# A three-layer decoder on eight cores: 32 constant matmuls put among the stages of TensorE, and both stage tables in a new order

## What was changed

Twenty matmuls of 256 half precision columns (stage `busy`) are placed in LAYER_1 around the Jacobi steps of group 0, and twelve in the first pair of layer 2; they read constants, and the bank that they write is written anew before it is read. Before the first data arrive, TensorE runs ten more of 512 columns on a tile that VectorE fills with ones. LAYER_1 stands in another order, and the short list of layer 2 is replaced by a written table, LAYER_2. The three products of a projection are ordered by part and no longer by column block, and the low part is waited for only ahead of the third. VectorE makes the low part of the first weight tile. xT and W_ba have a semaphore each, pack16, z of group 0 and w_kc_q are loaded earlier.

```diff
 LAYER_1 = """
...
+conv.0.6.1 conv.0.6.2 conv.0.6.3 tap.0.5 pj.0.5.1 conv.0.7.1 busy.0.0 pj.0.6.0 busy.0.1 split.8 conv.0.7.2 silu.0.1
...
+krs.0 pj.1.0.0 tap.1.0 decay.0.0 pj.1.0.1 decay.0.1 ssq.0 conv.1.0.2 pj.1.1.0 busy.0.2 conv.1.0.3 kht.0 conv.1.1.1
+pj.1.1.1 busy.0.3 tap.1.1 kk.0 conv.1.1.2 pj.1.2.0 split.10 busy.0.4 tap.1.2 pj.1.2.1 jac.0.0 conv.1.1.3 split.11
+busy.0.5 busy.0.6 kdec.0 jac.0.1 conv.1.2.1 busy.0.7 busy.0.8 jac.0.2 busy.0.9 jac.0.3 at.0 pj.1.3.0 split.12
+busy.0.10 jac.0.4 pre.1 split.13 conv.1.2.2 pj.1.3.1 jac.0.5 split.14 busy.0.11 conv.1.2.3 busy.0.12 tap.1.3 jac.0.6
+busy.0.13 split.15 jac.0.7 pj.1.4.0 conv.1.3.1 jac.0.8 mask.0.1 busy.0.14 conv.1.3.2 conv.1.3.3 pj.1.4.1 jac.0.9
+tap.1.4 busy.0.15 conv.1.4.1 jac.0.10 pj.1.5.0 conv.1.4.2 jac.0.11 pj.1.5.1 silu.1.0 conv.1.4.3 jac.0.12 conv.1.5.1
+tap.1.5 jac.0.13 pj.1.6.0 silu.1.1 split.16 jac.0.14 conv.1.5.2 conv.1.5.3 pj.1.6.1 busy.0.16 expand.0 split.17
+busy.0.17 conv.1.6.1 pj.1.7.0 tap.1.6 turn.0 conv.1.6.2 split.18 pj.1.7.1 mask.0.2 lev_y.0.0 tap.1.7 conv.1.6.3
+split.19 busy.0.18 lev_t.0.0 conv.1.7.1 conv.1.7.2 busy.0.19 z.0.0 plus_one.0 split.20 silu.1.2 conv.1.7.3 lev_y.0.1
...
+LAYER_2 = """
+A.0 rope.0.0 sign.0.0 B.0.0 rope.0.1 rope.0.2 split_q.2 sign.0.1 B.0.1 sign.0.2 B.0.2 A.1 C.0 rope.1.0 split_k.2
+B.1.0 D.0 rope.1.1 B.1.1 busy.0.0 scale.0 A.2 B.1.2 busy.0.1 busy.0.2 busy.0.3 busy.0.4 busy.0.5 split_q.3 busy.0.6
+E.0 rope.1.2 busy.0.7 sign.1.0 busy.0.8 split_o.0 B.2.0 busy.0.9 busy.0.10 F.0 rope.2.0 busy.0.11 split_q.4 C.1
...
+        def low_made(eng, n):
+
+            eng.wait_ge(*((g_wl, n) if n else (d_wl, 1)))
...
                 sp.dma_start(xT, a["xT"]).then_inc(l_xT, 16)
-                sp.dma_start(wba, a["W_ba"]).then_inc(l_xT, 16)
+                sp.dma_start(wba, a["W_ba"]).then_inc(l_wba, 16)
                 load_qkv(0, 0)
                 sp.dma_start(e.packs["pack32"], a["pack32"]).then_inc(l_32, 16)
                 load_qkv(0, 1)
+                sp.dma_start(e.packs["pack16"], a["pack16"]).then_inc(l_16, 16)
                 load_qkv(0, 2)
-                sp.dma_start(e.packs["pack16"], a["pack16"]).then_inc(l_16, 16)
-                for part in range(3):
-                    load_qkv(1, part)
+                load_qkv(1, 0)
                 load_z(0)
+                load_qkv(1, 1)
+                load_qkv(1, 2)
...
                 load_z(2)
+                sp.dma_start(e.wkq, a["w_kc_q"][0]).then_inc(e.first_wkq, 16)
                 load_z(3)
                 tile_split(sp, place["pj", GRP - 1, 7])
                 sp.dma_start(e.wq_in, a["WqT"][0]).then_inc(e.first_wq, 16)
-                sp.dma_start(e.wkq, a["w_kc_q"][0]).then_inc(e.first_wkq, 16)
...
+                def stay_busy(n):
+
+                    for _ in range(n):
+                        pe.matmul(Z, yl[:, 0, 0, :], yl[:, 0].rearrange("p h t -> p (h t)"), start=True, stop=True)
+
                 def gate_(n):
 
                     if n == 0:
-                        pe.wait_ge(l_xT, 32)
+                        pe.wait_ge(d_busy, 1)
+                        stay_busy(10)
+                        pe.wait_ge(l_xT, 16)
+                        pe.wait_ge(l_wba, 16)
...
-                def split_parts(n):
-
-                    tile_split(pe, n)
+                def project(bank, tile, ks):
+                    n = place[tile]
                     high, low = (w[n % RING].rearrange("p (k m) -> p k m", k=DC) for w in (wh, wl))
-                    return (high, xh), (high, xl), (low, xh)
-
-                def project(bank, tile, ks):
-                    for k in ks:
-                        for part, (w, x) in enumerate(split_parts(place[tile])):
+                    pe.wait_ge(a_wh, n + 1)
+                    for part, (w, x) in enumerate(((high, xh), (high, xl), (low, xh))):
+                        if n == 0 and part == 1:
+                            pe.wait_ge(d_xl, 1)
+                        if part == 2:
+                            low_made(pe, n)
+                        for k in ks:
                             ins = pe.matmul(bank, w[:, k, :], x[:, k, :], start=(k == 0 and part == 0),
                                             stop=(k == DC - 1 and part == 2))
                     return ins
...
+                def busy(n):
+
+                    pe.matmul(X[:, 0:2 * P], e.ident16, e.warm[:, 0:2 * P], start=True, stop=True)
...
-                act.wait_ge(l_xT, 32)
+                act.wait_ge(l_xT, 16)
                 act.activation(flat(xh), flat(xT), ACT.Copy).then_inc(a_xh, 1)
...
+                dve.memset(yl[:, 0], 1.0).then_inc(d_busy, 1)
                 dve.wait_ge(a_xh, 1)
                 dve.tensor_tensor(xl, xT, xh.bitcast(F32), ALU.subtract).then_inc(d_xl, 1)
+                dve.wait_ge(a_wh, 1)
+                dve.tensor_tensor(wl[0], raw_tile(0), wh[0].bitcast(F32), ALU.subtract).then_inc(d_wl, 1)
...
-                for n in range(2):
-                    split_tile(n)
+                split_tile(1)
...
         def run(eng, fns):
-            for slot in range(-3, PAIRS + 1):
-                for name, ahead, *args in ORDER:
-                    if name in fns and 0 <= slot + ahead < PAIRS:
-                        fns[name](slot + ahead, *args)
+            for name, u, *args in stages(LAYER_2):
+                if name in fns:
+                    fns[name](u, *args)
...
+                def busy(u, n):
+
+                    pe.matmul(bC[:, T:2 * T], e.ident16, e.warm[:, 0:T], start=True, stop=True)
```

More of the change, by code:

```diff
@@ L221 @@
 LAYER_1 = """
[L222 to L266, removed]
@@ L267 @@
-proj_out.3.0.2 ot_gate.3.0 first_queries.0.1 ot.3.1 ot_gate.3.1 acc.3.0 proj_out.3.0.3 proj_out.3.1.0 acc.3.1
-proj_out.3.1.1 proj_out.3.1.2 proj_out.3.1.3
-"""
-def layer_1_order():
-    for word in LAYER_1.split():
+gate.0.0 gate.0.1 tap.0.0 gate.0.2 conv.0.0.1 pj.0.0.0 conv.0.0.2 split.2 conv.0.0.3 pj.0.0.1 pj.0.1.0
+gate.0.3 gate.0.4 pj.0.1.1 tap.0.1 split.3 split.4 pj.0.2.0 conv.0.1.1 conv.0.1.2 pj.0.2.1 split.5 conv.0.1.3 conv.0.2.1
+pj.0.3.0 conv.0.2.2 conv.0.2.3 tap.0.2 pj.0.3.1 conv.0.3.1 conv.0.3.2 pj.0.4.0 tap.0.3 pj.0.4.1 conv.0.3.3
@@ new lines @@
+conv.0.4.1 pre.0 silu.0.0 conv.0.4.2 conv.0.4.3 conv.0.5.1 tap.0.4 pj.0.5.0 split.6 conv.0.5.2 conv.0.5.3 split.7
+conv.0.6.1 conv.0.6.2 conv.0.6.3 tap.0.5 pj.0.5.1 conv.0.7.1 busy.0.0 pj.0.6.0 busy.0.1 split.8 conv.0.7.2 silu.0.1
+pj.0.6.1 split.9 tap.0.6 pj.0.7.0 silu.0.2 pj.0.7.1 conv.0.7.3 tap.0.7 kv.0 silu_q.0 conv.1.0.1 knorm.0 squares.0
+krs.0 pj.1.0.0 tap.1.0 decay.0.0 pj.1.0.1 decay.0.1 ssq.0 conv.1.0.2 pj.1.1.0 busy.0.2 conv.1.0.3 kht.0 conv.1.1.1
+pj.1.1.1 busy.0.3 tap.1.1 kk.0 conv.1.1.2 pj.1.2.0 split.10 busy.0.4 tap.1.2 pj.1.2.1 jac.0.0 conv.1.1.3 split.11
@@ new lines @@
+busy.0.17 conv.1.6.1 pj.1.7.0 tap.1.6 turn.0 conv.1.6.2 split.18 pj.1.7.1 mask.0.2 lev_y.0.0 tap.1.7 conv.1.6.3
+split.19 busy.0.18 lev_t.0.0 conv.1.7.1 conv.1.7.2 busy.0.19 z.0.0 plus_one.0 split.20 silu.1.2 conv.1.7.3 lev_y.0.1
+z.0.1 split.21 lev_t.0.1 z.0.2 lev_y.0.2 split.22 lev_t.0.2 z.0.3 silu_q.1 solve0.0.0 kv.1 solve1.0.0 squares.1
+krs.1 decay.1.0 decay.1.1 solve2.0.0 ssq.1 state.0.0 kht.1 knorm.1 state.0.1 kk.1 ksqs.0 pj.2.0.0 jac.1.0 pj.2.1.0
+pj.2.0.1 split.23 jac.1.1 tap.2.0 conv.2.0.1 onorm.0.0 solve0.0.1 jac.1.2 pj.2.1.1 conv.2.0.2 tap.2.1 conv.2.0.3
@@ new lines @@
+jac.1.3 conv.2.1.1 conv.2.1.2 solve1.0.1 jac.1.4 pre.2 pj.2.2.0 split.24 tap.2.2 pj.2.2.1 split.25 split.26
+conv.2.1.3 jac.1.5 solve2.0.1 tap.2.3 conv.2.2.1 pj.2.3.0 jac.1.6 conv.2.2.2 pj.2.3.1 tap.2.4 conv.2.2.3 osum.0
+conv.2.3.1 jac.1.7 outs.0 ot.0.0 ot_gate.0.0 tap.2.5 conv.2.3.2 jac.1.8 pj.2.4.0 pj.2.4.1 conv.2.3.3 jac.1.9 at.1
+proj_out.0.0.0 onorm.0.1 split.27 conv.2.4.1 kdec.1 mask.1.1 pj.2.5.0 jac.1.10 conv.2.4.2 silu.2.0 pj.2.5.1
+conv.2.4.3 jac.1.11 mask.1.2 split.28 conv.2.5.1 proj_out.0.0.1 tap.2.6 silu.2.1 tap.2.7 jac.1.12 conv.2.5.2
@@ new lines @@
+split.29 pj.2.6.0 conv.2.5.3 ot.0.1 plus_one.1 silu.2.2 split.30 jac.1.13 pj.2.6.1 ot_gate.0.1 jac.1.14 pj.2.7.0
+pj.2.7.1 expand.1 conv.2.6.1 turn.1 proj_out.0.1.0 conv.2.6.2 lev_y.1.0 proj_out.0.0.2 lev_t.1.0 split.31
+proj_out.0.1.1 conv.2.6.3 lev_y.1.1 conv.2.7.1 z.1.0 conv.2.7.2 lev_t.1.1 proj_out.0.1.2 lev_y.1.2 conv.2.7.3
+proj_out.0.0.3 lev_t.1.2 silu_q.2 split.32 proj_out.0.1.3 acc.0.0 z.1.1 solve0.1.0 acc.0.1 kv.2 squares.2 krs.2
+decay.2.0 solve1.1.0 ssq.2 split.33 solve2.1.0 kdec.2 decay.2.1 state.1.0 kht.2 z.1.2 knorm.2 kk.2 ksqs.1 state.1.1
@@ new lines @@
+onorm.1.0 jac.2.0 pj.3.0.0 split.34 z.1.3 jac.2.1 at.2 pj.3.0.1 conv.3.0.1 tap.3.0 jac.2.2 pj.3.1.0 conv.3.0.2
+solve0.1.1 conv.3.0.3 tap.3.1 conv.3.1.1 pj.3.1.1 jac.2.3 context_rows.0 solve1.1.1 pj.3.2.0 conv.3.1.2 jac.2.4
+split.35 solve2.1.1 tap.3.2 split.36 tap.3.3 ot.1.0 split.37 jac.2.5 osum.1 conv.3.1.3 pj.3.2.1 jac.2.6 pj.3.3.0
+onorm.1.1 split.38 conv.3.2.1 conv.3.2.2 jac.2.7 silu.3.0 tap.3.4 ot_gate.1.0 outs.1 pj.3.3.1 mask.2.1 silu.3.1
```

(86 more changed lines are left out.)

## What the kernel has to compute

```python
# layer 1
mixed = silu(causal_conv4(x @ W_qkv))               # 512 -> 4096: q, k (8 heads), v (16 heads)
z = x @ W_z
beta, g = sigmoid(x @ W_b), -exp(A_log) * softplus(x @ W_a + dt_bias)
for t in range(256):                                # state S: 128 x 128 for each head
    S = S * exp(g[t])
    S = S + k[t] (outer) (v[t] - k[t] @ S) * beta[t]
    o[t] = q[t] @ S
x = layernorm(x + (rmsnorm(o) * silu(z)) @ W_out)
# layer 2
q = rope((x @ Wq.T) @ w_kc_q) @ W_qr
scores = softmax(q @ k_r.T)
x = layernorm(x + ((scores @ kv_r) @ w_kc_kv.T) @ Wo.T)
# layer 3
xq = quantised(rms_norm(x))
x = layernorm(x + (silu(xq @ sign(W_g).T) * (xq @ sign(W_u).T)) @ sign(W_d).T)
```

## Where the time went without the edit

| | before |
|---|---|
| median of 3 runs | 414.25 us (411.84 to 456.18) |
| profiled execution, its own time | 413.53 us |
| span of the slowest core in it (core 2) | 411.8 us |
| spans of the eight cores | 405.7 to 411.8 us |
| TensorE busy, core 2 | 371.8 us, 90% of the span |
| VectorE, ScalarE, GpSimd busy | 233.1, 234.8, 248.6 us |
| mean granted TensorE clock, cores 2 and 7 | 0.964 and 0.988 |

### Profiler output for the unedited kernel

The page is one execution under the profiler, slowest core; times in us unless marked ns, Lnnn a source line. Parts: engine busy times, 40 slices in busy tenths (PEclk is TensorE's granted clock), DMA queues, the critical chain, the costliest instruction groups (busy, mean ns, idle before and its releaser), DMA issues. The chain is left out here.

```text
span 411.8 us, 7946 instructions; the slowest of 8 cores (405.7 to 411.8 us)
## 1 busy us (share of the span) xinstructions
PE 371.8 (90%) x3023; PEld 303.3 (74%) x3023; DVE 233.1 (57%) x464; ACT 234.8 (57%) x496; POOL 248.6 (60%) x216
## 2 busy tenths in 40 slices
PE   3689888999999999999999987869999999898993
PEld 3679787998869977896559546658888887556782
DVE  1654856268754678464543356628655785454544
ACT  2578416964457545774434423577867776446660
POOL 0468578748995689949902722955869853342332
PEclk9989858999999999999999999969999999999998
DMA  7999040200009200092005309998695761000001
GB/s 162 319 306 246 10 154 2 102 2 4 0 4 281 117 2 2 2 287 97 3 2 189 119 0 206 298 318 251 174 285 172 242 186 70 2 0 2 0 2 51
DMA packets 11702, 48.05 MB, mean 117 GB/s; under 512 B 1296, under 2 KB 1808, under 8 KB 9872
## 3 DMA queue, kind: packets, MB, share of 16 engines
q1 hardware_dynamic: 11664, 47.54, 38.0%
HBM read 47.01 MB, written 0.52 MB: 115 GB/s over the span
## 5 line engine op out<-in xcount | busy, mean ns | idle before, releaser
L526 PE MATMUL bank<-xh,w_high 128*128 128x256 f32 x192 | 63.5, 331 | 6.6 <-POOL w_low L1147 3.0
L1147 POOL TENSOR_TENSOR w_low<-wp,w_high 128x512 fp32r<-128x512 f32 x32 | 40.6, 1282 | 29.7 <-ACT w_high L834 29.5
L526 PE MATMUL bank<-xl,w_high 128*128 128x256 f32 x192 | 57.6, 300 | 0.0
L526 PE MATMUL bank<-xh,w_low 128*128 128x256 f32 x192 | 57.5, 299 | 0.0
L1647 POOL TENSOR_TENSOR rot<-rot 128x1024 f32<-128x1024 f32 (+1 forms) x16 | 29.5, 1848 | 34.9 <-DVE rot L1562 34.9
L526 PEld LDWEIGHTS bank<-xh,w_high 128*128 128x128 f32 x192 | 39.9, 208 | 8.0 <-issue 5.5
L526 PEld LDWEIGHTS bank<-xl,w_high 128*128 128x128 f32 x192 | 40.3, 210 | 0.1
L526 PEld LDWEIGHTS bank<-xh,w_low 128*128 128x128 f32 x192 | 40.2, 209 | 0.0
L769 PE MATMUL bank<-wo,at 128*128 128x512 f32 x64 | 33.7, 621 | 0.0
L622 PEld LDWEIGHTS bank<-tc,mneg 128*128 128x128 f16 x448 | 17.1, 99 | 12.6 <-DVE tc L1038 7.1
L1002 DVE SCALAR_TENSOR_TENSOR yv<-bank,pack,yv 128x255 f32<-128x255 f32 (+2 forms) x48 | 22.8, 478 | 5.5 <-ACT yv L843 4.7
(11 more groups left out here) (276 smaller groups left out, 1115.0 us busy)
## 6 DMA issues: line engine op xcount, KB each, us to landing
wp<-in_W_qkv SPq DMA_DIRECT2D x8, 512.0 KB, 11.5
wp<-in_W_qkv SPq DMA_DIRECT2D x4, 1024.0 KB, 12.3
wz<-in_W_z SPq DMA_DIRECT2D x4, 1024.0 KB, 9.8
wo<-in_W_out SPq DMA_DIRECT2D x4, 1024.0 KB, 10.7
wkq<-in_w_kc_q SPq DMA_DIRECT2D x4, 768.0 KB, 10.4
wkv<-in_WgT SPq DMA_DIRECT2D x6, 512.0 KB, 7.2
wp<-in_WqT SPq DMA_DIRECT2D x6, 512.0 KB, 9.4
wkv<-in_WuT SPq DMA_DIRECT2D x5, 512.0 KB, 10.8
```

Of the source, the lines that this page charges most:

```text
L526: ins = pe.matmul(bank, w[:, k, :], x[:, k, :], start=(k == 0 and part == 0), stop=(k == DC - 1 and part == 2))
L1147: pool.tensor_tensor(wl[n % RING], raw_tile(n), wh[n % RING].bitcast(F32), ALU.subtract).then_inc(g_wl, 1)
```

## Expected

TensorE was taken to bound the kernel, busy for 371.8 of 411.8 us on the slowest core. Terms of 5 + 1.5 + 1.5 + 1 - 2 = 7 us less than 413.5 gave 406.5 us, range 399.5 to 413.5.

## Timing with the edit

Run time went down by 0.64%.

| | before | after |
|---|---|---|
| median | 413.87 us (20 runs) | 412.32 us (20 runs) |
| lowest | 411.84 us | 406.81 us |
| ratio to before | 1 | 0.9936, 95% interval 0.9915 to 0.9956 |
| profiled execution, spans of its cores | 405.7 to 411.8 us | 404.0 to 412.3 us |
| TensorE begins layer 2, earliest and latest core | 241.5 and 246.6 us | 237.2 and 239.4 us |

The kernel is faster, by 0.64%, or 2.6 us of 413.9. The forecast was 7 us. Every ratio leaves out the executions in which the cores of one die are held back and those over 1.5% above the fastest of their kernel, among them the traced one of the changed kernel (414.13 us); by the medians of all 20 the gain is 1.5 us. Groups and pairs are counted from 0.

A forecast was written before the change was run, and what follows sets the result against it.

The forecast's parts named there:

- The clock in layer 1: Jacobi steps of group 0: twenty matmuls fill the gaps, so the slowest core behaves as core 7 did; 5 us less.
- The other stages of layer 1: New order of the other stages, counted in one term without naming a layer: 1 us less.
- The first projection: First projection no longer waits 3.0 us for the low part, but weights arrive at the DMA's pace: 1.5 us less.
- The ten matmuls at the start: Kernel start: they fit into the 5.2 us in which TensorE waits for data, and save nothing by themselves.
- The twelve matmuls of layer 2: First pair of layer 2: they stand in the 4.4 us wait for the softmax's product; 1.5 us less from the clock.
- The price of all 32: Added matmuls of both layers: 0.13 us each, 4.2 us busy, perhaps half outside waits; 2 us more.
- The new order of layer 2: Layer 2's table had no term of its own; the new order of the other stages counted as 1 us less.
- The strongest way to the slower side: Clock falls later, added matmuls run at half clock, TensorE waits for GpSimd's splits: about 423 us; slower by over 2%: 0.06.

## Looking back

### Why the prediction was right in direction and wrong in size

**Main cause of the measured outcome.** The change shortened layer 1 by about 7 us (the latest core began layer 2 at 239.4 us, against 246.6) and gave most of it back in layer 2, above all through the place of one word in the new table. The stage that splits the last group of w_kc_q was put ahead of the stage F of pair 2, one pair earlier than before; ScalarE stood in it 3.6 to 6.0 us for a load on the eight cores, while the copy that TensorE's next projection needed stood behind it, TensorE waited 2.6 to 4.9 us near 302 us on all eight cores, and its clock fell afterwards on seven of them. With that one word moved behind F's copy the ratio to the kernel before went from 0.9936 (0.9915 to 0.9956) to 0.9855 (0.9812 to 0.9898): 0.0081 of 413.9 is 3.4 us.

**The clock in layer 1: right, and nearly in size.** The prediction took 5 us for the fall of the clock among the Jacobi steps of group 0, and gave them to the twenty constant matmuls. From ScalarE's copy of the eighth projection tile to that of the sixteenth core 2 took 33.1 us before and 28.7 after, 4.4 us less; core 7, which had kept most of its clock, took 28.5 and 28.7. All eight cores now show 1.00 from 45 to 65 us and take 28.7 us. The fast core was a sound measure of what the slowest could win.

**Who earned it: mostly the matmuls, as predicted.** With the twenty taken out of the changed kernel, the clock was 0.74 to 0.95 from 45 to 65 us and the stretch took 29.8 to 31.7 us, on average no less than before (27.6 to 33.1). So of the 4.4 us on the slowest core about 3.0 are the matmuls' and 1.4 the new order's. In the whole time their part was not resolved (0.9951, 0.9916 to 0.9987, without them). Whether they would hold the clock in the old order was not tried.

**The other stages of layer 1: undersized.** The 1 us counted for the new order was too little here. From the copy of the sixteenth tile to the first matmul of layer 2 the eight cores took 180.7 to 182.2 us before and 178.2 to 179.9 after, 2.4 us less on core 2 and 3.9 on core 7. Without the twenty matmuls it was 178.1 to 178.3, so this part is the order's.

**The first projection: oversized.** The wait of 3.0 us for the low part of the first tile was to give 1.5 us. It became a wait of 3.4 us for the high part, and the eighth tile's copy ended at 31.8 us against 32.5 on core 2: 0.7 us, and 0.9 on average over the eight cores.

**The ten matmuls at the start: right.** They were to save nothing. TensorE began the 16 matmuls of W_ba 0.5 us later on core 2 (5.68 us against 5.17) and was through with them in 1.90 us instead of 3.62, but then waited those 3.4 us for the high part, and the first tile's matmuls took 0.41 us as before.

**The twelve matmuls of layer 2: the step failed.** They were to fill the wait of 4.4 us for the first softmax and keep the clock, for 1.5 us. The wait was closed by the order itself, which puts the scores of the first pair ahead of two blocks of the second pair's B and not of one, so that TensorE has more to do while the softmax runs: with the twelve taken out no core waited for it either, and with the old order of layer 2 put back behind the new layer 1 the wait was 5.7 us in one piece on core 6 (before: 3.6). Without the twelve the clock from 255 to 275 us was the same, 0.91 to 1.00 (before: 0.83 to 0.91), and the ratio was 0.9910, not above 0.9936. The price of all 32 was set low as well: 0.13 us each, 4.2 us in all, was the share of one in 64 that ran back to back, and the 32 were busy for 4.8 and 2.2 us, 7.0 in all, on core 6; how much of it lay on the path the runs do not resolve.

**The new order of layer 2: the step that broke the sum.** The prediction had one term, 1 us gained, for both tables, and asked of no stage of the new layer 2 what it would wait for. From the first matmul of layer 2 to the end the eight cores took 163.0 to 166.1 us before and 165.3 to 174.8 after: where the term had a gain, the slowest core (2 before, 6 after) lost 9.4 us. With the one word moved it was 160.3 to 166.7, and with the old order put back 163.7 to 167.0. The rest of core 6's loss beyond its wait of 4.9 us and the fall of the clock is spread over other waits, among them 2.9 us for the copy `qr`; it was not taken apart. The strongest way to the slower side named waits for weight splits of GpSimd in groups 1 to 3 of layer 1; what came was a wait for a load, held by ScalarE, in layer 2.

With the misplaced word put right, the median was 407.62 us, close to the 406.5 forecast. That closeness is partly luck: layer 1 gave a little more than its terms, and the twelve matmuls of layer 2 and the first projection less.

### What to carry to other kernels

In a hand-written table that several in-order engines share, a stage that may wait for a load belongs as late as its first reader allows: ask of each such stage what stands behind it on the same engine and who waits for that. Here the split was placed one pair of heads ahead of where it had stood, in front of a copy that TensorE needed at once. A fast core and a slow core of one execution give the price of a clock fall; whether fillers or a better order should pay it is a separate question, and taking the fillers out answers it: the time between two fixed points around them (28.7 us against 29.8 to 31.7) showed what the time of the whole kernel could not.

### What the runs showed of the hardware

- The clock was low where TensorE was far from idle by the profile: 8.84 us busy of 10 at 0.50 on core 2 before, with matmuls of 16 columns among them. The same 8.84 us went with 1.00 after. Busy time in the profile does not tell which it will be. The Trainium skill, TensorE: Matmul & The Clock Gate, section "What's actually happening", says that the lower level is the default and activity lifts it; the first projection agrees, at 0.41 us for a matmul that takes 0.28 us later.
- The stretch from 10 to 20 us reads 1.00 before and 0.50 after on core 2, yet the matmuls of the first tile take the same time in both. Before, the row reads 1.00 up to 20 us, although each matmul takes 0.41 us until about 17 us and 0.28 from 19.5:

```profile
12.11 0.42 PE L526 MATMUL bank<-xl,w_high 128*128 128x256 f32 x1
...
12.19 0.41 PE L562 MATMUL bank<-xh,w_low 128*128 128x256 f32 x1
```

  The first row is of before, the second of after. A granted clock of 1.00 ahead of the first fall has to be checked against a duration.
- The kernel before is steady: 17 of 20 executions lie from 411.84 to 414.28 us. Of the changed kernel's 20, 16 spread from 406.81 to 414.13 us. Its cores meet the load of w_kc_q at different times (waits of 2.6 to 4.9 us on the eight of one execution), and where the load came early, on two cores of the kernel without the twelve matmuls, those two took 160.4 and 163.5 us from layer 2 to the end, the other six 165.1 to 173.3; that this makes the spread is likely, and was not tested.
